# A graph network's edge sort takes its mark tables from DRAM instead of making them a second time

## The diff under test

The count sends each finished table to DRAM on the SyncE queue, and makes a table in a ring slot only once the slot's last store has landed. The sort loads the tables from there on the same queue, into the ring slot that TensorE has left, beside the small load of the first places; VectorE makes no tables in the sort. A table is 125 rows of 2500 bf16 values, 625 KB; 80 MB are written and 80 MB read in all.

```diff
+    marks_d = dram("marks_d", [CS * QP, KC * T], BF16)
...
 # the count
+                    def body(j, r, n):
+                        sp.wait_ge(s_hot, j + 1)
+                        sp.dma_start(marks_d[bass.ds(j * QP, QP), :], hot[r][0:QP, :, :].rearrange("p k t -> p (k t)"))\
+                            .then_inc(s_kept[r], 16)
+                    part_loop(sp, body)
+                    for r in range(RING):
+                        sp.wait_ge(s_kept[r], 16 * len(range(r, CS, RING)))
...
                     def body(j, r, n):
                         if since(j, RING):
                             dve.wait_ge(s_cnt, j - (RING - 1))
+                            dve.wait_ge(s_kept[r], n * 16)
                         mark(dve, hot[r], j).then_inc(s_hot, 1)
...
 # the sort
+                s_hot = [sem(f"sort_marks_loaded{r}") for r in range(RING)]
...
                             sp.wait_ge(s_rk, j - (RING - 1))
                         else:
                             sp.wait_ge(s_zero, j + 1)
+                        sp.dma_start(hot[r][0:QP, :, :].rearrange("p k t -> p (k t)"), marks_d[bass.ds(j * QP, QP), :])\
+                            .then_inc(s_hot[r], 16)
                         sp.dma_start(hot[r][QP:QP + 2, :, :].rearrange("p k t -> p (k t)"),
                                      ranks_d[bass.ds(j, 1), :, :].rearrange("j h x -> (j h) x")).then_inc(s_base[r], 16)
...
                     def body(j, r, n):
-                        hold(pe, s_hot, j + 1)
+                        hold(pe, s_hot[r], n * 16 + 16)
                         hold(pe, s_base[r], n * 16 + 16)
+                        if not since(j, 1):
+                            hold(pe, s_zero, RING + 1)
...
-                    mark(dve, hot[0], 0).then_inc(s_hot, 1)
+                    dve.sem_inc(s_zero, 1)
...
                         step(dve.tensor_copy(to_row[:, :], to_row_i[:, :]))
-                        mark(dve, hot[(r + 1) % RING], j + 1).then_inc(s_hot, 1)
```

More of the change, by code:

```diff
@@ L716, in program @@
                 s_in, s_io, s_hot, s_cnt = (sem(f"count_{n}") for n in ("loaded", "iota", "hot_made", "counted"))
+                s_kept = [sem(f"count_marks_stored{r}") for r in range(RING)]
                 block = c.enter_context(nc.Block())
@@ L871, in program @@
                 s_base = [sem(f"sort_bases{r}") for r in range(RING)]
-                s_zero, s_w, s_hot, s_rk, s_ext, s_put, s_out, s_row, s_beg, s_tg, s_to = (
+                s_hot = [sem(f"sort_marks_loaded{r}") for r in range(RING)]
+                s_zero, s_w, s_rk, s_ext, s_put, s_out, s_row, s_beg, s_tg, s_to = (
                     sem(f"sort_{n}") for n in (
-                        "cleared", "weights", "hot_made", "ranked", "picked", "placed", "sorted", "rows_summed",
+                        "cleared", "weights", "ranked", "picked", "placed", "sorted", "rows_summed",
                         "groups_begun", "targets_summed", "targets_done"))
```

## What the kernel has to compute

```python
pair_emb = jnp.concatenate([node_emb[src], node_emb[dst]], axis=-1)
h = jax.nn.relu(pair_emb @ W1 + b1)
interaction = h @ W2 + b2
gate = jax.nn.sigmoid(interaction @ Wg + bg)
gated = interaction * gate
summed = jax.ops.segment_sum(gated, src, num_segments=N)
...
x = _layernorm(x + _L0_gnn_ref(x, edge_index, ...), axis=-1)
```

## The kernel as it stood

| | |
|---|---|
| time, median of 3 runs | 23953.5 us (23953.28 to 23966.04) |
| profiled execution: its own time, its span | 23965.94 us, 23964.2 us |
| busy over the span: TensorE, VectorE, ScalarE, GpSimd | 5837.6, 10512.4, 4092.5, 16675.6 us |
| count, 542 to 728 us: TensorE busy, VectorE busy | 158.37, 185.93 us of 186 |
| sort, 1200 to 1700 us: TensorE busy, VectorE busy, GpSimd busy | 395.95, 466.09, 243.25 us of 500 |
| DMA: mean busy share of the 16 engines in the count, in the sort | 0.00, 0.12 |

### One profiled run, no edit

How to read it: one execution, slowest core, us unless ns; L and a number is a source line. 1 busy time by engine, 2 the same in 40 slices (tenths; PEclk the granted TensorE clock), 3 DMA queues, 4 the chain that set the end, 5 groups by cost and what they waited for, 6 DMA issues and landing times. The chain is left out here.

```text
span 23964.2 us, 165349 instructions
## 1 busy us (share of the span) xinstructions
PE 5837.6 (24%) x34864; PEld 4101.3 (17%) x34865; DVE 10512.4 (44%) x16062; ACT 4092.5 (17%) x4905; POOL 16675.6 (70%) x17388
## 2 busy tenths in 40 slices
PE   1777899998600000000000000000000080000001
PEld 1334777777500000000000000000000040000000
DVE  3997666666555555552222223222222352222223
ACT  0000111111123333321111111111111141111111
POOL 3345777777577777767777777777777717777775
PEclk9655777777655555555555555555555595555555
DMA  5011111111333333322222222122222282222221
GB/s 222 4 3 9 28 28 28 28 28 28 38 107 106 106 106 106 106 71 50 54 54 54 54 54 49 46 54 54 54 54 54 47 340 62 54 54 54 54 54 43
DMA packets 862028, 1558.26 MB, mean 65 GB/s; under 512 B 474164, under 2 KB 498360, under 8 KB 843036
## 3 DMA queue, kind: packets, MB, share of 16 engines
q0 software_dynamic: 588016, 661.44, 15.7%
q10 hardware_dynamic: 81025, 530.68, 5.3%
q1 hardware_dynamic: 192677, 363.26, 4.3%
HBM read 783.65 MB, written 770.54 MB: 65 GB/s over the span
## 5 line engine op out<-in xcount | busy, mean ns | idle before, releaser
L1106 POOL DMA_INDIRECT G<-tabB_d,idx x3240 | 3084.2, 952 | 1005.7 <-issue 977.3
L1455 POOL DMA_INDIRECT c2e_G<-tabH_d,c2e_idx x3125 | 2977.5, 953 | 970.4 <-issue 951.9
L1455 POOL DMA_INDIRECT c1e_G<-tabH_d,c1e_idx x3125 | 2977.5, 953 | 970.3 <-issue 952.0
L1455 POOL DMA_INDIRECT e_G<-tabG_d,e_idx x3125 | 2973.0, 951 | 965.5 <-issue 951.9
L1455 POOL DMA_INDIRECT e_G<-y_d,e_idx x3125 | 2954.4, 945 | 988.8 <-issue 951.7
L1598 PE MATMUL psum<-ident,fin_c 128*128 128x128 f32 x4 | 1.5, 487 | 8122.6 <-PEq L189 8122.6
L1598 PE MATMUL psum<-ident,fin 128*128 128x128 f32 x4 | 1.5, 488 | 7948.3 <-PEq L189 7948.3
L1598 PEld LDWEIGHTS psum<-ident,fin_c 128*128 128x128 f32 x4 | 1.0, 312 | 8122.9 <-issue 8122.9
L1598 PEld LDWEIGHTS psum<-ident,fin 128*128 128x128 f32 x4 | 1.0, 313 | 7949.0 <-issue 7949.0
L1545 DVE COPY e_wd<-e_contc 128x25 f32<-128x25 f32 x125 | 24.4, 195 | 2946.4 <-DMA e_G<-y_d,e_idx 2946.4
L909 POOL DMA_INDIRECT sorted_d<-s_rows,target x384 | 695.1, 1810 | 755.2 <-DVE target L1005 643.4
(11 more groups left out here) (518 smaller groups left out, 18751.3 us busy)
## 6 DMA issues: line engine op xcount, KB each, us to landing
state_d<-e_rows ACTq DMA_DIRECT2D x250, 825.0 KB, 3.7
y_d<-yb SPq DMA_DIRECT2D x98, 2048.0 KB, 6.3
state_d<-c1e_rows ACTq DMA_DIRECT2D x125, 825.0 KB, 3.7
state_d<-c2e_rows ACTq DMA_DIRECT2D x125, 825.0 KB, 3.7
firstrows_d<-zeros ACTq DMA_DIRECT2D x32, 3125.0 KB, 16.4
e_Br<-firstrows_d SPq DMA_DIRECT2D x125, 800.0 KB, 4.5
G<-tabB_d,idx POOLq DMA_INDIRECT x3240
e_G<-tabG_d,e_idx POOLq DMA_INDIRECT x3125, 2.6
```

Source lines behind the costliest of these rows:

```text
L1106: pool.indirect_dma_start(out=G[r][:, t, :], out_offset=None, in_=tabB_d, in_offset=bass.IndirectOffsetOnAxis(ap=idx[r][:, t:t + 1], axis= ...
L1455: pool.indirect_dma_start(out=G[r][:, t, :], out_offset=None, in_=table, in_offset=bass.IndirectOffsetOnAxis(ap=idx[r][:, t:t + 1], axis=0))\
```

## Expected

VectorE was taken to set the pace in count and sort, with TensorE close behind in the sort. The sum was 23953.5 - 183 + 61 + 5 = about 23837 us, with 23790 to 23905 holding it 8 times in 10.

## Timing with the edit

Change in run time: +1.1%.

The kernel after takes 24221.44 us (median of 6 runs, 24207.13 to 24221.84), the kernel before beside it 23958.78 us (6 runs): a ratio of 1.0108, 95% interval 1.0095 to 1.0121. The forecast was 23837 us, 23790 to 23905.

A forecast was written before the change was run, and what follows sets the result against it.

The forecast's parts named there:

- The gain in the sort: Sort: taking the mark out of VectorE's chain saves 1.43 us per block, 183 us, less up to 10 us for TensorE.
- few tenths: Sort: TensorE's ranks end after 9.62 us, VectorE's shortened block takes 9.69 us, so ranks arrive just in time.
- The load hidden: Sort: the 625 KB load, asked for more than a block ahead, should be hidden.
- The price in the count: Count: writing 625 KB per block makes each block 1.9 us in place of 1.42, +61 us.
- The way to slower: Count: one queue's stores go one at a time, 3.7 us each, +292 us, about 24062 us; slower had chance 0.04.

## Review

### Why the prediction was wrong

The main cause: in the count, the stage that makes the tables, each store is a transfer of 125 rows, and 125 rows go to 5 of the 16 DMA engines (their busy share is 0.32, near 5/16, and exactly five rows are under way at once for 0.90 of the time). The store then takes 4.94 us per block and sets the pace of the count, which grows from 180.7 to 627.7 us, against 190 us gained in the sort. With the same kernel storing 128 rows, three of them zeros that nobody reads, the count took 212.1 us, and the kernel 23800.68 us in place of 24221.44.

**The gain in the sort: right, and a little small.** The forecast said that VectorE sets the sort's pace, that making a table of marks costs it 1.43 us per block, 183 us in all, and that TensorE's ranks for the next block would still come in time, with up to 10 us off. Measured: 11.15 to 9.65 us per block, 190 us gained. The ranks ended 0.07 us before they were read in the block shown, so what was left was thinner than the "few tenths" of the forecast, but VectorE did not wait for them: from 1300 to 2400 us, inside the sort, the profile has no wait of VectorE on TensorE.

**The load hidden: right.** 625 KB per block are loaded from DRAM in the sort, also 125 rows at a time. The load queue is busy for 18.7% of 16 engines over 114 loads in 1100 us, which is 5.8 us on each of five engines for a load; that fits into a block of 9.65 us. The only wait for a load into this ring is TensorE's, 26.9 us before the first block, where it waited 32.4 us in all for tables of VectorE in the kernel before.

**The price in the count: the step that failed.** The forecast took 1.9 us per block, +61 us, from two other stores of the kernel: 2048 KB in 6.3 us, and 825 KB in 3.7 us. The term measured 4.94 us and +447 us. Both of those are stores of 128 rows in the program, and their rates (325 and 223 GB/s; with the profile's KB of 1024 bytes 333 and 228, which changes nothing here) are rates that five engines do not reach: the store here ran at 126 GB/s, 25 GB/s for each of five engines. The big store the forecast priced by keeps the engines busy for 0.93 of the time in its own stage; its queue in the kernel before, 19300 to 19700 us:

```profile
q1 hardware_dynamic: 10882, 158.60, 93.1%
```

Bytes over a rate was the wrong size to carry over; the number of rows sets how many engines take part. The four sizes of store that were run:

| rows of a store | engines, if the count of rows must divide evenly | rows under way at once, most often | DMA busy share, measured | us per block, measured |
|---|---|---|---|---|
| 124, and the last row in a second transfer | 4, and 1 | 4 | 0.25 | 6.19 |
| 125 | 5 | 5 | 0.32 | 4.94 |
| 126 | 14 | 14 | 0.82 | 2.13 |
| 128 | 16 | 16 | 0.95 | 1.67 |

From the 125 rows, 4.94 / 25 = 0.198 us per row on one engine; 31 rows on each of four, with the single row on one of them, make 6.1 to 6.3 us, and 6.19 was measured. The rule is stated by the Trainium skill, DMA: Bandwidth & Descriptors, section "Why a DMA increments its semaphore by 16 and not by 1": a transfer is dealt to the largest number of engines up to 16 that divides the outermost dimension of both its source and its target. By that rule 124 rows get 4, 125 get 5, 126 get 14 and 128 get 16, and the rows under way and the shares in the table agree.

**The way to slower: the wrong mechanism.** The forecast's rival was that the stores of one queue go one at a time, 3.7 us each, ending at 24062 us; slower had a chance of 0.04. That understated the loss, and the queue was not the limit. With a third of the stores on a second queue the count took 5.27 us per block and the engines' share was 0.31, as on one. The Trainium skill, DMA: Bandwidth & Descriptors, section "Issuing engines are not separate DMA queues", says that DMAs run on the same 16 engines whichever engine issued them; this run agrees. That the ring of three tables is too short for the landing is ruled out too: with 128 rows VectorE waited 15.4 us in all for stores in the same ring, in place of 435.5.

**What the forecast could have read.** The rest of its sum was sound, if cautious: with 128 rows the count cost 212.1 - 180.7 = 31 us more (61 forecast) and the kernel ended 151 us below the kernel before (23951.48 beside it), where 117 had been forecast. What was missing was in the trace of the kernel before: just ahead of the count two loads into the same 125 partitions run at 134 GB/s with a DMA share of 0.32. The price of this store should have been read there: 625 KB at 134 GB/s is 4.7 us per block, 128 x (4.7 - 1.42) = +420 us, and the forecast would have been a loss of about 420 - 183 = 237 us.

### What to carry to other kernels

When a change adds a transfer to a stage, size it by a transfer of the same row count, not of the same bytes: a DMA share that sits at 4/16 or 5/16 while something waits for that transfer, as with 124 and 125 rows here, is a sign that the rows are dealt to few engines. Where the buffer allows it, pad the rows to a number that is dealt to many; here three unread rows of zeros made each store three times as fast, and one made it more than twice as fast. A second queue was no remedy.

### What the runs showed that was not expected

TensorE's granted clock in the count was 1.00 (2.4 GHz) in the kernel before and with 128 rows, 0.91 on average with 126, 0.58 with 125 rows on two queues, and 0.50 with 125 on one queue and with 124 and the last row apart: the lower level, 1.2 GHz. TensorE waited 2.7 us on average for each block's table with 125 rows on one queue and 4.0 us with 124 and one. The five matmuls of a block took 2.27 us with 125 rows and about 1.23 us at the full clock. It cost nothing on top, since VectorE waited for the store in 125 of its 128 blocks and never for those matmuls.

The indirect adds of the sort landed later beside the loads, a median of 5.1 us after issue where it had been 3.0 us, and the profile shows no engine waiting for them from 1300 to 2400 us.
